# Expert and attention projections of a vision transformer split into column tiles of 32, with separate waits and a mask added by TensorE

## The chip, the cores and the metric

The kernel runs on all 8 NeuronCores of one Trainium2 chip (two dies of four cores). The batch of 16 images is split, two images to a core; the cores exchange nothing. The time is the device time of the slowest core, in microseconds.

## What is computed

A small vision transformer, all in f32, on 51 tokens of 192 features per image (two class tokens and 7 x 7 patches):

```python
h = tokenizer(x)                       # convolutions, Haar wavelet packet, gated mix, norm
h = concat([cls_tok, h])               # 51 tokens
h = h + rwkv(norm(h))                  # layer 0
h = h + ffn(norm(h))                   # layer 1
h = h + attention_24(norm(h))          # layer 2: 8 heads in 3 groups of channels, exp softmax
h = h + switch_moe(norm(h))            # layer 3: 8 experts, silu(x@w1)*(x@w2)@w3, hidden 512, top 1
h = h + attention_12x64(norm(h))       # layer 4: 12 heads of 64
h = h + soft_moe(norm(h))              # layer 5: 4 experts, 256 slots each
h = h + causal_attention(norm(h))      # layer 6: 12 heads of 16, w = where(causal, w, -inf)
h = h + moe_shared_top2(norm(h))       # layer 7: 8 routed experts, hidden 192, and a shared one, hidden 768
```

Every expert is computed for every token and weighted by its gate (zero for those not chosen).

## The kernel before

One program per core, one basic block per engine; the order on each engine is the order in which the code is written, and semaphores carry every dependence between engines. The two images lie side by side: 2 x 51 tokens are 102 moving columns (`tok(...)[:, :, 0:T]`, NT = 102), or 128 with each image padded to 64 (NX = 128). Layers are numbered n = 0 to 7, as in the list above; `att1`, `att2`, `att3` are n = 2, 4, 6, `moe1` and `moe3` are n = 3 and 7, SOFT is n = 5.

Between layers, `normalize_dve` (VectorE, with one Sqrt on ScalarE) writes the normalized tokens `xn` in two halves of the features, `layernorm_pe` turns each half on TensorE into a PSUM bank (L544), ScalarE copies half 0 to `xm[:, 0]` (L519) and VectorE half 1 to `xm[:, 1]` (L532). In the packed layers (2, 3, 4, 6, 7) half 0 holds 128 features and half 1 the last 64 twice, so that two projections can use the row halves 0 to 63 and 64 to 127 at once. All engines then wait on one semaphore, `ln_xt`, for both copies (`xt_ready`). While TensorE has nothing to do, `stay_warm` (L186) lets it multiply zeros in bf16; how many such matmuls stand at each place is in the table `WARM`.

`moe_pe` is the expert stage on TensorE: the router (L1112), then for each expert e `hidden_full` (L1134; gate and up projection on features 0 to 127, each of 4 blocks of 128 weight columns in layer 3, 3 of 128 for a shared expert's half and 2 of 96 for a routed one in layer 7) and `hidden_halves` (L1145; the last 64 features, gate on row half 0, up on row half 1), accumulated in PSUM; ScalarE takes the silu of the gate (L1178), VectorE multiplies it with the up part into `ht` (L1237), and `down_pe` (L1158) projects back. Even experts run full, halves; odd ones halves, full; a down projection stands one expert late between them. VectorE then adds the result with its gate (L1258, L1263); layer 3 ends with a CAST to bf16 (L1270) and one more multiply-add.

`attn_pe` is the attention on TensorE: half pairs (L778) and full blocks (L783) of the q and k projections, 128 weight columns each; copies of q by ScalarE (L930) and k by VectorE (L993); scores (L801, in the first attention L798 and L799), the value projection (L806, L809), softmax on VectorE and ScalarE (mask L1044, max L1046, subtract L1047, exp L945, sum L1051, and in the second attention a multiplication with the inverse sums, L1054), turning of the probabilities (L822), their copies (L948), the weighing of the values (L832, L847, L859) and the output projection (L566). In the first attention the inverse sums are spread over 32 columns by VectorE (L1023), turned by TensorE (L877) and copied by ScalarE (L952). Values are copied by ScalarE (L986).

GpSimd splits the first weights of layer 5's experts into a high and a low part (`soft_pool`: CAST L1455, TENSOR_TENSOR L1457), each when its load has landed; SyncE issues these loads when given down projections of layer 3 are done.

The profile shows two records, and two weight loads, for each f32 matmul.

## Time and profile before

| | us |
|---|---|
| median of 3 runs | 244.1 |
| lowest, highest | 243.34, 244.16 |
| the profiled execution | 243.1 |
| its span on the slowest core (core 1; first to last instruction) | 241.3 |
| spans of the other cores | 239.0 to 241.2 (core 2) |
| TensorE busy on core 1 | 225.1 (93%), of which 50.1 is filler (L186) |
| VectorE, ScalarE, GpSimd busy | 121.1, 99.1, 56.5 |
| layer 3 on TensorE | 80.2 to 114.2 |
| layer 7 on TensorE | 213.9 to 238.0 |

Times within the span are counted from its first instruction, on core 1. TensorE's busy time says little by itself, since it holds the filler; what counts is which engine's work ends each stage. A row of the timeline merges records of one kind that follow each other; its duration runs to the end of the last, whose own duration (about 0.22 to 0.35 us) overlaps the next row, so a pace is taken from start to start.

### The profile page before, as it was taken

What the parts mean: (1) busy time and instruction counts of PE and PEld (TensorE: products, weight loads), DVE (VectorE), ACT (ScalarE), POOL (GpSimd) and SP (SyncE); (2) the same over time, 40 slices, a digit from 0 to 9 for tenths busy, and PEclk for the clock granted to TensorE, in tenths of its full rate; (3) what the DMA queues carried; (4) which work ended last, traced back from release to release, by engine and by line L of the source; (5) the groups of instructions that cost most, each with busy time, mean ns of one, the idle gap of its engine ahead of it and who ended that gap; (6) DMA issues with size and microseconds to landing.
All of it is one profiled execution on the core that took longest, in us unless ns stands there. A gap on an engine that the chain in (4) does not pass through costs nothing.

```text
span 241.3 us, 4644 instructions; the slowest of 8 cores (239.0 to 241.3 us)
## 1 busy us (share of the span) xinstructions
PE 225.1 (93%) x1867; PEld 171.4 (71%) x1867; DVE 121.1 (50%) x340; ACT 99.1 (41%) x195; POOL 56.5 (23%) x76
## 2 busy tenths in 40 slices
PE   7999999799999999999798999989999899999794
PEld 3686658386777899999484656976877567669793
DVE  1867866713694522213536449694343344363633
ACT  2634136273096601004325458765335122572113
POOL 5898940800000400076493000000000010000000
PEclk9999999999889999999999999999999999999999
DMA  4999999995000663699994093000000000000000
GB/s 109 256 257 222 383 314 326 341 334 213 5 0 3 183 234 109 185 268 252 270 275 130 11 279 152 3 0 3 0 0 3 0 3 0 3 0 3 0 3 13
DMA packets 9622, 31.03 MB, mean 129 GB/s; under 512 B 1744, under 2 KB 3100, under 8 KB 9248
## 3 DMA queue, kind: packets, MB, share of 16 engines
q1 hardware_dynamic: 9456, 30.14, 42.7%
q10 hardware_dynamic: 144, 0.59, 0.7%
q8 instruction: 15, 0.25, 0.4%
q14 instruction: 7, 0.06, 0.1%
HBM read 30.64 MB, written 0.08 MB: 127 GB/s over the span
## 4 chain that ended last, share of the span: by engine, by line
PE 74%; DVE 15%; DMA 3%; issue 2%; ACT 2%; SPq 1%; DVEq 0%; ACTq 0%
PE ps L1134 9%; PE ps L186 9%; PE ps L1158 7%; PE ps L1145 5%; PE ps L1375 5%; PE ps L1395 4%; DMA early<-in_pl_w 3%; PE ps L783 3%; PE ps L566 3%; PE ps L1364 2%; DVE early L405 2%; PE ps L1365 2%; PE ps L822 2%; PE ps L778 2%; PE ps L1332 2%
## 5 line engine op out<-in xcount | busy, mean ns | idle before, releaser
L186 PE MATMUL ps<-idle 128*128 128x512 bf16 x191 | 50.1, 393 | 1.3 <-POOL idle L1685 1.3
L186 PEld LDWEIGHTS ps<-idle 128*128 128x128 bf16 x191 | 19.1, 103 | 18.8 <-issue 3.8
L181 ACT ACT_TABLE_LOAD x21 | 26.9, 1283 | 1.1 <-PEq L1913 0.7
L1178 ACT ACTIVATE early<-ps 128x408 f32<-128x408 f32 (+2 forms) x18 | 7.6, 423 | 39.3 <-PE ps L1145 30.3
L1134 PE MATMUL ps<-xm,big_w 128*128 128x102 f32 (+1 forms) x192 | 23.2, 270 | 0.0
L1237 DVE TENSOR_TENSOR ht<-early,ps 128x408 f32<-128x408 f32 (+2 forms) x18 | 8.5, 471 | 28.6 <-ACT early L1178 19.7
L1134 PEld LDWEIGHTS ps<-xm,big_w 128*128 128x128 f32 (+1 forms) x192 | 21.5, 182 | 0.8
L1158 PE MATMUL ps<-big_w,ht 128*128 128x192 f32 (+1 forms) x96 | 18.4, 331 | 1.3 <-DVE ht L1237 1.3
L1711 POOL MEMSET early<- 128x384 f32 x1 | 0.4, 418 | 68.8 <-DVE xn L510 68.8
L1158 PEld LDWEIGHTS ps<-big_w,ht 128*128 128x128 f32 (+1 forms) x96 | 15.3, 190 | 1.6 <-DVE ht L1237 1.5
L387 POOL TENSOR_SCALAR early<-ident,vec 96x96 f32<-96x96 f32 x27 | 14.3, 547 | 3.3 <-DMA ident<-in_ident 3.3
L1457 POOL TENSOR_TENSOR soft_w_low<-big_w,soft_w_high 97x1536 fp32r<-97x1536 f32 x4 | 13.7, 3436 | 0.3
L515 ACT ACTIVATE std<-mv,eps 128x1 f32<-128x1 f32 x9 | 2.6, 294 | 24.3 <-DVE mv L484 24.1
L1455 POOL CAST soft_w_high<-big_w 97x1536 fp32r<-97x1536 f32 x4 | 5.8, 1462 | 27.0 <-DMA big_w<-in_soft_w 23.8
L1364 PE MATMUL ps<-xw,dispatch_high 128*128 128x384 f32 x32 | 11.4, 357 | 0.8 <-issue 0.8
L1145 PE MATMUL ps<-xm,big_w 64*128 64x102 f32 (+1 forms) x192 | 11.9, 270 | 0.0
L1145 PEld LDWEIGHTS ps<-xm,big_w 64*128 64x128 f32 (+1 forms) x192 | 10.5, 178 | 1.7 <-issue 1.6
L1365 PE MATMUL ps<-xw,dispatch_low 128*128 128x384 f32 x32 | 10.8, 338 | 0.0
L1565 DVE TENSOR_TENSOR xw<-ps,xw 64x768 fp32r<-64x768 f32 x8 | 7.6, 955 | 4.7 <-ACT xw L1490 4.6
L405 DVE SCALAR_TENSOR_TENSOR early<-early,vec 96x98 f32<-96x98 f32 x35 | 9.4, 334 | 0.0
L1490 ACT ACTIVATE xw<-ps 64x768 fp32r<-64x768 f32 x8 | 6.4, 803 | 7.2 <-PE ps L1353 7.1
L1395 PEld LDWEIGHTS ps<-big_w,ht 128*128 128x128 f32 x48 | 7.7, 190 | 2.3 <-DVE ht L1576 2.3
(256 smaller groups left out, 421.0 us busy)
## 6 DMA issues: line engine op xcount, KB each, us to landing
big_w<-in_m_up SPq DMA_DIRECT2D x8, 768.0 KB, 19.9
big_w<-in_soft_w SPq DMA_DIRECT2D x8, 576.0 KB
big_w<-in_m_down SPq DMA_DIRECT2D x8, 384.0 KB, 21.5
big_w<-in_m_up SPq DMA_DIRECT2D x8, 288.0 KB, 6.5
attn_w<-in_a_qk SPq DMA_DIRECT2D x1, 1152.0 KB, 7.8
big_w<-in_m_down SPq DMA_DIRECT2D x8, 144.0 KB, 8.2
attn_w<-in_m_shared_up SPq DMA_DIRECT2D x1, 1152.0 KB, 8.1
attn_w<-in_a_qk SPq DMA_DIRECT2D x1, 960.0 KB, 15.8
```

The lines of the kernel that those rows point to most:

```text
L181: act.activation(warm[:, c:c + 1], eps[:, :], fn)
L186: pe.matmul(ps[:, bank, :], idle[:, 0:128], idle, start=True, stop=True)
L387: ins = pool.tensor_scalar(diagonal[CONVS.index(name)][:, tap, :], ident[0:DH, 0:DH], w, None, ALU.mult)
L405: ins = v.scalar_tensor_tensor(to, x, w, to, ALU.mult, ALU.add)
L1134: m = pe.matmul(ps[0:rows_, 2 * (e % 2) + w, NT * m4:NT * m4 + NT], up[:, w, rows_ * m4:rows_ * m4 + rows_], tok(xm[:, 0, :])[:, :, 0:T], ...
L1145: m = pe.matmul(ps[0:rows_, 2 * (e % 2) + w, NT * m4:NT * m4 + NT], up[at, 2, rows_ * m4:rows_ * m4 + rows_], tok(xm[at, 1, :])[:, :, 0:T] ...
L1158: m = pe.matmul(ps[:, 4 + e % 2, 0:D], x[:, m4, :], down[:, m4, :], start=m4 == 0, stop=m4 == nc_ - 1)
L1364: pe.matmul(o, dt_hi[b][:, c0:c0 + 128], xw[q % 2][b][:, cols], start=True, stop=False)
L1365: m = pe.matmul(o, dt_lo[b][:, c0:c0 + 128], xw[q % 2][b][:, cols], start=False, stop=True)
L1375: m = pe.matmul(ps[64 * b:64 * b + 64, 6 + part, 0:384], ct[:, 2 * q + sc, TP * b:TP * b + TP], hid[2 * sc + b][:, 384 * part:384 * part + ...
L1395: m = pe.matmul(ps[:, 4, 0:D], ub[:, m6, :], soft_w[q][1][:, m6, :], start=m6 == 0, stop=m6 == 5)
L1457: pool.tensor_tensor(w1_lo[e], soft_w[e][0], w1_hi[e], ALU.subtract).then_inc(SS["w_split"], 1)
```

## The change

- **Column tiles.** In `hidden_full`, `hidden_halves` and the q and k projections, a matmul with 128 weight columns becomes four with 32, each writing its own 32 partitions of the same PSUM columns; with 96 weight columns it becomes three of 32. The moving operand is the same for all of them.
- **Separate waits.** `ln_xt` is split in `ln_xt_act` and `ln_xt_dve`. The work on the half that ScalarE copies waits for the first alone; in layers 2, 4 and 6 that is now half 1, which is normalized and turned first. In the expert stages the first expert's gate projection on half 0 runs ahead of the wait for the other half, and ahead of the router.
- **Third attention.** The causal mask is added by TensorE (`causal`: identity by mask, written into the score banks ahead of the scores), not by VectorE; the value projection stands ahead of the scores and its copies ahead of the exps; the two output halves lie in two banks and are copied by ScalarE and VectorE.
- **Second attention.** The turned probabilities are copied by VectorE, not ScalarE.
- **First attention.** The inverse sums are not spread: TensorE multiplies a column of them, read 32 times, with the identity, in tiles of 32; VectorE copies the last of the six turned banks.
- **GpSimd** waits for the second attention's second set of probabilities (`p_ready`) before the last low part (e = 3).
- **Filler.** 13 counts in `WARM` become smaller, and one (`between`) is new.

```diff
-    "norm": (19, 7, 7, 8, 11, 7, 9, 8), "turned": (1, 1, 2, 3, 2, 2, 2, 2),
+    "norm": (19, 7, 7, 8, 11, 7, 9, 8), "turned": (1, 1, 1, 1, 1, 1, 0, 1),
-    "copies": {"a1": 3, "a2": 3, "a3": 5}, "scores": {"a1": (0, 0, 0, 0), "a2": (0, 0, 0, 0), "a3": (0, 3, 0, 1)}, "softmax": {"a1": 4, "a2": 4, "a3": 5},
-    "turn": {"a2": 3, "a3": 3}, "weigh": {"a1": 0, "a2": 0, "a3": 2},
+    "copies": {"a1": 3, "a2": 3, "a3": 0}, "scores": {"a1": (0, 0, 0, 0), "a2": (0, 0, 0, 0), "a3": (0, 0, 0, 0)}, "softmax": {"a1": 4, "a2": 3, "a3": 3},
+    "between": 1, "turn": {"a2": 3, "a3": 1}, "weigh": {"a1": 0, "a2": 0, "a3": 1},
...
+        def causal(pe, bank):
+            pe.matmul(ps[:, bank, 0:3 * T], ident[:, :], cmask[:, :].unsqueeze(1).to_broadcast([128, 3, T]), start=True,
+                      stop=False)
...
+        def halves_of(n):
+            return (1, 0) if n in (2, 4, 6) else (0, 1)
+        def first_turned(eng, n):
+            eng.wait_ge(S["ln_xt_act"], n + 1)
+        def second_turned(eng, n):
+            eng.wait_ge(S["ln_xt_dve"], n + 1)
...
                 for half in range(2):
                     rows_ = slice(64 * half, 64 * half + 64)
-                    o, x, first = operands(pair[half], rows_, 1)
-                    pe.matmul(o, c.w_qk[rows_, len(c.blocks) + p, :], x, start=first, stop=False)
+                    bank, o, x, first = operands(pair[half], rows_, 1)
+                    for at, n in QK_TILES:
+                        pe.matmul(ps[at:at + n, bank, o], c.w_qk[rows_, len(c.blocks) + p, at:at + n], x, start=first,
+                                  stop=False)
+            if c.tag == "a3":
+                value_halves()
+            second_turned(pe, c.n)
...
+            if c.tag == "a3":
+                causal(pe, 6)
+                causal(pe, 7)
+                value_full().then_inc(c.sems["v_mm"], 1)
...
                     for i in range(n):
-                        m = pe.transpose(ps[:, bank, 128 * i:128 * i + 128],
-                                         c.spread[:, first + i, :, :].rearrange("p j d -> p (j d)"), ident[:, :])
+                        for j in range(4):
+                            head = 4 * (first + i) + j
+                            m = pe.matmul(ps[32 * j:32 * j + 32, bank, 128 * i:128 * i + 128],
+                                          total[:, head:head + 1].to_broadcast([128, 32]), ident[:, :], start=True, stop=True)
...
-                    if c.masked:
-                        causal = cmask[:, :].unsqueeze(1).unsqueeze(2).to_broadcast([128, per_half, c.per, T])
-                        link(v.tensor_tensor(arg, sv, causal, ALU.add))
-                        sv = arg
...
+                if c.tag == "a2":
+                    turned_out(v, c, v.tensor_copy)
...
+        def column_tiles(m):
+            n = 32 if m == 128 else 32
+            return [(at, n) for at in range(0, m, n)]
         def moe_pe(pe, c):
+            def hidden_full(e, first, gate_up=(0, 1)):
+                rows_, nc_, up, _, _ = c.experts[e]
+                for w in gate_up:
+                    for m4 in range(nc_):
+                        for at, n in column_tiles(rows_):
+                            m = pe.matmul(ps[at:at + n, 2 * (e % 2) + w, NT * m4:NT * m4 + NT],
+                                          up[:, w, rows_ * m4 + at:rows_ * m4 + at + n], tok(xm[:, 0, :])[:, :, 0:T],
+                                          start=first and m4 == 0, stop=not first and m4 == nc_ - 1)
...
+            pe.wait_ge(c.loaded[0], c.arrived[0])
+            hidden_full(0, True, (0,))
+            second_turned(pe, c.n)
...
                 for m4 in range(nc_):
                     for w in range(2):
-                        at = slice(64 * w, 64 * w + 64)
-                        m = pe.matmul(ps[0:rows_, 2 * (e % 2) + w, NT * m4:NT * m4 + NT],
-                                      up[at, 2, rows_ * m4:rows_ * m4 + rows_], tok(xm[at, 1, :])[:, :, 0:T],
-                                      start=first and m4 == 0, stop=not first and m4 == nc_ - 1)
+                        half = slice(64 * w, 64 * w + 64)
+                        for at, n in column_tiles(rows_):
+                            m = pe.matmul(ps[at:at + n, 2 * (e % 2) + w, NT * m4:NT * m4 + NT],
+                                          up[half, 2, rows_ * m4 + at:rows_ * m4 + at + n], tok(xm[half, 1, :])[:, :, 0:T],
+                                          start=first and m4 == 0, stop=not first and m4 == nc_ - 1)
...
                 pool.tensor_copy(w1_hi[e], soft_w[e][0]).then_inc(SS["w_split"], 1)
                 pool.wait_ge(SS["w_split"], 2 * e + 1)
+                if e == 3:
+                    pool.wait_ge(att2.sems["p_ready"], 2)
                 pool.tensor_tensor(w1_lo[e], soft_w[e][0], w1_hi[e], ALU.subtract).then_inc(SS["w_split"], 1)
```

**TensorE at the start of layer 3.** A row gives the line, the operation, output and inputs, the output's partitions by columns, and how many stand in a row. Before: filler, router, then expert 0 (full, L1134), the halves of experts 0 and 1 (L1145), expert 1 (full), down projections (L1158) between full projections.

```order
L186 MATMUL ps<-idle 128x512 x3
L1112 MATMUL ps<-wrouter,xm 128x8 x2
L1134 MATMUL ps<-xm,big_w 128x102 x8
L1145 MATMUL ps<-xm,big_w 128x102 x16
L1134 MATMUL ps<-xm,big_w 128x102 x8
L1158 MATMUL ps<-big_w,ht 128x192 x4
L1134 MATMUL ps<-xm,big_w 128x102 x8
L1158 MATMUL ps<-big_w,ht 128x192 x4
L1145 MATMUL ps<-xm,big_w 128x102 x16
```

Now (L1173 full, L1184 router, L1208 halves, L1221 down):

```order
L186 MATMUL ps<-idle 128x512
L1173 MATMUL ps<-xm,big_w 32x102 x16
L1184 MATMUL ps<-wrouter,xm 128x8 x2
L1173 MATMUL ps<-xm,big_w 32x102 x16
L1208 MATMUL ps<-xm,big_w 32x102 x64
L1173 MATMUL ps<-xm,big_w 32x102 x32
L1221 MATMUL ps<-big_w,ht 128x192 x4
L1173 MATMUL ps<-xm,big_w 32x102 x32
L1221 MATMUL ps<-big_w,ht 128x192 x4
L1208 MATMUL ps<-xm,big_w 32x102 x64
```

Four of the eight full matmuls of expert 0, now 16 of 32 columns, stand ahead of the router; the order behind it is the same, with four times as many matmuls of 32 partitions around unchanged down projections.

**ScalarE in the third attention**, from the copy of q to the copy of the output. Before (L945 exp, L986 values, L948 turned probabilities, L960 output):

```order
L930 ACTIVATE early<-ps 128x384 [waits a3_qk_mm]
L945 ACTIVATE early<-early 128x6x51 [waits a3_arg] x2
L986 ACTIVATE early<-ps 64x6x16 [waits a3_v_mm,a3_zeroed]
L986 ACTIVATE early<-ps 64x6x16 x3
L948 ACTIVATE early<-ps 128x384 [waits a3_turn_mm] x2
L960 ACTIVATE ht<-ps 96x256 [waits a3_o_mm]
```

Now (L1038 values, L997 exp, L1001 turned probabilities, L1013 output):

```order
L982 ACTIVATE early<-ps 128x384 [waits a3_qk_mm]
L1038 ACTIVATE early<-ps 64x6x16 [waits a3_v_mm,rows_cleared]
L1038 ACTIVATE early<-ps 64x6x16 x3
L997 ACTIVATE early<-early 128x6x51 [waits a3_arg] x2
L1001 ACTIVATE early<-ps 128x384 [waits a3_turn_mm] x2
L1013 ACTIVATE ht<-ps 96x128 [waits a3_o_mm]
```

The four value copies moved from behind the exps to ahead of them, and the output copy covers one half.

**GpSimd, the last two splits for layer 5** and the first memset of layer 6. Before:

```order
L1455 CAST soft_w_high_52<-big_w 97x1536 [waits ln_xt,soft_loaded2]
L1457 TENSOR_TENSOR soft_w_low_56<-big_w,soft_w_high_52 97x1536 [waits soft_w_split]
L1455 CAST soft_w_high_53<-big_w 97x1536 [waits soft_loaded3]
L1457 TENSOR_TENSOR soft_w_low_57<-big_w,soft_w_high_53 97x1536 [waits soft_w_split]
L1711 MEMSET early 128x384 [waits ln_xn,resid]
```

Now:

```order
L1520 CAST soft_w_high_52<-big_w 97x1536 [waits ln_xt_dve,soft_loaded2]
L1524 TENSOR_TENSOR soft_w_low_56<-big_w,soft_w_high_52 97x1536 [waits soft_w_split]
L1520 CAST soft_w_high_53<-big_w 97x1536 [waits soft_loaded3]
L1524 TENSOR_TENSOR soft_w_low_57<-big_w,soft_w_high_53 97x1536 [waits a2_p_ready,soft_w_split]
L1779 MEMSET early 128x384 [waits ln_xn,resid]
```

The last low part gained a wait for the second attention's probabilities; the memsets for the third attention stay queued behind it.

## Rows read from the trace of the kernel before

**Rows 1.** Page, part 4: the chain that ended last, shares of the span by engine.

```profile
PE 74%; DVE 15%; DMA 3%; issue 2%; ACT 2%; SPq 1%; DVEq 0%; ACTq 0%
```

**Rows 2.** Timeline, TensorE, first experts: start, duration, engine, line, operation, shapes, records.

```profile
87.88 1.93 PE L1134 MATMUL ps<-xm,big_w 128*128 128x102 f32 x16
89.64 1.49 PE L1158 MATMUL ps<-big_w,ht 128*128 128x192 f32 x8
91.06 2.03 PE L1145 MATMUL ps<-xm,big_w 64*128 64x102 f32 x32
93.02 2.03 PE L1134 MATMUL ps<-xm,big_w 128*128 128x102 f32 x16
94.89 1.49 PE L1158 MATMUL ps<-big_w,ht 128*128 128x192 f32 x8
```

**Rows 3.** Timeline, TensorE, last experts, 96 weight columns.

```profile
229.49 0.86 PE L1134 MATMUL ps<-xm,big_w 128*96 128x102 f32 x8
230.19 0.84 PE L1158 MATMUL ps<-big_w,ht 96*128 96x192 f32 x4
```

**Rows 4.** Timeline, TensorE, first attention: turning (L822), weighing (L832), inverses (L877).

```profile
71.72 1.09 PE L822 MATMUL ps<-ident,early 128*128 128x128 f32 x8
72.75 0.65 PE L832 MATMUL ps<-early 128*32 128x64 f32 x32
73.33 0.87 PE L877 MATMUL ps<-ident,early 128*128 128x128 f32 x6
```

**Rows 5.** Timeline, TensorE, second attention: scores, two column tiles of 64.

```profile
124.16 1.42 PE L801 MATMUL ps<-early 64*64 64x51 f32 x48
```

**Rows 6.** Timeline, start of the first experts: the copies and the router.

```profile
79.52 0.28 ACT L519 ACTIVATE xm<-ps 128x128 f32<-128x128 f32 x1 [1.09 <-PE ps L544]
...
79.78 0.29 DVE L532 COPY xm<-ps 128x128 f32<-128x128 f32 x1 [0.42 <-PE ps L544]
...
80.23 0.60 PE L1112 MATMUL ps<-wrouter,xm 128*128 128x8 f32 x4
```

**Rows 7.** Timeline, end of the first experts: GpSimd and VectorE.

```profile
112.56 3.44 POOL L1457 TENSOR_TENSOR soft_w_low<-big_w,soft_w_high 97x1536 fp32r<-97x1536 f32 x1
...
114.83 1.28 DVE L1270 CAST early<-early 128x192 bf16<-128x192 f32 x1
```

**Rows 8.** Timeline, second attention, from the softmax to the weighing.

```profile
125.65 3.43 POOL L1457 TENSOR_TENSOR soft_w_low<-big_w,soft_w_high 97x1536 fp32r<-97x1536 f32 x1
...
127.70 1.72 DVE L1054 TENSOR_TENSOR early<-early,small 128x306 f32<-128x306 f32 x1
...
128.02 1.97 ACT L986 ACTIVATE early<-ps 64x384 f32<-64x384 f32 x4 [0.47 <-PE ps L809]
...
130.06 0.48 DVE L1054 TENSOR_TENSOR early<-early,small 128x306 f32<-128x306 f32 x1
...
131.72 1.44 PE L847 MATMUL ps<-early 64*64 64x64 f32 x48
```

**Rows 9.** Timeline, third attention, from the scores to the weighing.

```profile
202.87 0.48 DVE L1044 TENSOR_TENSOR early<-ps,cmask 128x306 f32<-128x306 f32 x1 [1.96 <-PE ps L801]
...
206.18 1.00 ACT L986 ACTIVATE early<-ps 64x96 f32<-64x96 f32 x4
...
207.21 0.87 ACT L948 ACTIVATE early<-ps 128x384 f32<-128x384 f32 x2
...
207.84 0.89 PE L859 MATMUL ps<-early 128*64 128x32 f32 x24
```

**Rows 10.** Timeline, last experts: first silu, first down projection, the later wait.

```profile
217.27 0.41 ACT L1178 ACTIVATE early<-ps 128x306 f32<-128x306 f32 x1
...
219.03 1.16 PE L1158 MATMUL ps<-attn_w,ht 128*128 128x192 f32 x6
...
226.32 0.92 PE L1158 MATMUL ps<-big_w,ht 96*128 96x192 f32 x4 [1.30 <-DVE ht L1237]
```

**Rows 11.** Windows: length, busy us of each engine (instructions), granted clock, DMA share, GB/s.

```profile
65.00:68.60 3.60, 3.60 (x13) 2.17 (x13) 3.53 (x10) 2.13 (x6) 0.00 (x0) 0.53 0.00 0
```

More of the change, by code:

```diff
@@ L500, in normalize_dve @@
                 link(v.tensor_scalar(rstd[:, :], rstd[:, :], live[:, 1:2], None, ALU.mult))
-            for half in range(2):
+            for half in halves_of(n):
                 if n not in PACKED:
@@ L771, in operands, with value_halves, value_full @@
                 x = xm[rows_, part, :] if kind == "q" else tok(xm[rows_, part, :])[:, :, 0:T]
-                return ps[:, banks[i], n * (i - i0):n * (i - i0) + n], x, i == i0
+                return banks[i], slice(n * (i - i0), n * (i - i0) + n), x, i == i0
+            def value_halves():
+                first = c.tag == "a3"
+                for par in range(2):
+                    rows_ = slice(64 * par, 64 * par + 64)
+                    m = pe.matmul(ps[:, c.v_bank[par], 0:c.vw], xm[rows_, 1, :], c.w_v[rows_, 2, :], start=first,
+                                  stop=not first)
+                return m
+            def value_full():
+                first = c.tag != "a3"
+                for par in range(2):
+                    m = pe.matmul(ps[:, c.v_bank[par], 0:c.vw], xm[:, 0, :], c.w_v[:, par, :], start=first, stop=not first)
+                return m
             for p, pair in enumerate(c.pairs):
@@ L781, in attn_pe @@
                 for block in group:
-                    o, x, _ = operands(block, slice(0, 128), 0)
-                    m = pe.matmul(o, c.w_qk[:, c.blocks.index(block), :], x, start=False, stop=block is group[-1])
+                    _, o, x, _ = operands(block, slice(0, 128), 0)
+                    for at, n in QK_TILES:
+                        m = pe.matmul(ps[at:at + n, bank, o], c.w_qk[:, c.blocks.index(block), at:at + n], x, start=False,
+                                      stop=block is group[-1])
                 m.then_inc(c.sems["qk_mm"], 1)
+            if c.tag == "a3":
+                causal(pe, 6)
+                causal(pe, 7)
+                value_full().then_inc(c.sems["v_mm"], 1)
             stay_warm(pe, WARM["copies"][c.tag], S_BANK)
@@ L801, in attn_pe @@
                             m = pe.matmul(o[:, T * ch:T * ch + T], c.q[at, ch, TP * b:TP * b + TP], ks[:, 0, :],
-                                          start=True, stop=True)
+                                          start=not c.masked, stop=not c.masked or ch == c.nch - 1)
                 m.then_inc(c.sems["s_mm"], 1)
-                stay_warm(pe, WARM["scores"][c.tag][g], 3)
-            for par in range(2):
-                pe.matmul(ps[:, c.v_bank[par], 0:c.vw], xm[:, 0, :], c.w_v[:, par, :], start=True, stop=False)
-            for par in range(2):
-                rows_ = slice(64 * par, 64 * par + 64)
-                m = pe.matmul(ps[:, c.v_bank[par], 0:c.vw], xm[rows_, 1, :], c.w_v[rows_, 2, :], start=False, stop=True)
-            m.then_inc(c.sems["v_mm"], 1)
+                stay_warm(pe, WARM["scores"][c.tag][g], c.fill_banks[0])
+            if c.tag != "a3":
+                value_full()
+                value_halves().then_inc(c.sems["v_mm"], 1)
             if c.tag == "a1":
@@ L895, in attn_pe @@
                     turn(t)
+                    if (c.tag, t) == ("a3", 0):
+                        stay_warm(pe, WARM["between"], c.fill_banks[1])
                 stay_warm(pe, WARM["turn"][c.tag], c.fill_banks[1])
@@ L967, in turned_out @@
             for u0 in range(0, c.units, c.fill):
-                for u in range(u0, u0 + c.fill, 4):
+                for u in range(u0, min(u0 + c.fill, 20), 4):
                     nu = min(4, u0 + c.fill - u)
@@ L994, in attn_dve @@
             ins.then_inc(c.sems["k_ev"], 1)
-            v.wait_ge(c.sems["zeroed"], 1)
-            bmax, mx, total = small[:, 32:72], small[:, 72:96], small[:, 96:120]
+            v.wait_ge(S["rows_cleared"], c.cleared)
             if c.tag == "a1":
@@ L1128, in hidden @@
                     hidden_full(e, False)
-            def hidden_full(e, first):
-                rows_, nc_, up, _, _ = c.experts[e]
-                for w in range(2):
-                    for m4 in range(nc_):
-                        m = pe.matmul(ps[0:rows_, 2 * (e % 2) + w, NT * m4:NT * m4 + NT],
-                                      up[:, w, rows_ * m4:rows_ * m4 + rows_], tok(xm[:, 0, :])[:, :, 0:T],
-                                      start=first and m4 == 0, stop=not first and m4 == nc_ - 1)
-                    if not first:
-                        m.then_inc(c.sems["hid_mm"], 1)
             def hidden_halves(e, first):
@@ L1143, in hidden_halves @@
                     for w in range(2):
-                        at = slice(64 * w, 64 * w + 64)
-                        m = pe.matmul(ps[0:rows_, 2 * (e % 2) + w, NT * m4:NT * m4 + NT],
-                                      up[at, 2, rows_ * m4:rows_ * m4 + rows_], tok(xm[at, 1, :])[:, :, 0:T],
-                                      start=first and m4 == 0, stop=not first and m4 == nc_ - 1)
+                        half = slice(64 * w, 64 * w + 64)
[3 more added lines that the diff above has]
+                                          start=first and m4 == 0, stop=not first and m4 == nc_ - 1)
                         if not first and m4 == nc_ - 1:
```

103 lines of the change are left out of this document (62 added, 41 removed).

## The prediction

> **What bounds the kernel now.** I read the page's chain first: the work that ended last is 74% TensorE and 15% VectorE [rows 1], so a microsecond off TensorE counts wherever TensorE stands in that chain, and one off VectorE counts in the softmax parts. Then the timeline, stage by stage, of core 1, the slowest. The first expert stage (80.2 to 114.2 us) is TensorE without a gap. An f32 matmul leaves two records, so eight projections of 128 weight columns are the "x16" of L1134. Behind a down projection they hold TensorE for 1.76 us, 0.110 each; two row halves (L1145, x32) run side by side in 1.96, one pair per 0.110 plus a change of shape [rows 2]. With 96 weight columns and the same 102 moving columns a record takes 0.70/8 = 0.0875 [rows 3]. So with 128 columns it is the weights that set the pace, and with 96 the moving stream. The attention softmaxes and layernorms are chains through VectorE and ScalarE, where TensorE runs filler (L186).
>
> **Column tiles.** The row nearest to the new form is L832: 128 rows by 32 weight columns, four PSUM quadrants in turn, 32 records of 64 moving columns [rows 4]. To the next row are 0.58 us; less one change of shape (0.15, below) that is 0.43 for eight groups of four, 0.054 a group, which is 64/102 of 0.0875 (0.055). So four tiles share one stream, and a group of four should take 0.0875 where one record took 0.110: 0.0225 saved. With 96 columns (three tiles) nothing is saved, as the stream is the bound already, nor with 128 moving columns (0.0875 x 128/102 = 0.11). The halves become eight tiles (two row halves by four). No row shows that; I take the stream again (0.0875, 0.0225 saved). The other end is the pace at which small records of two column tiles follow each other, (1.42 - 0.22)/47 = 0.026 [rows 5], 0.21 for eight. I lean to the near end, since L832 already goes at 0.0135 per record, and eight of those are 0.11.
>
> **Shape changes, which the edit adds.** L822 (full) lasts 1.03 to the first L832 (32 columns) for eight records of 0.11, 0.15 over; L877 behind L832 is six of these in 0.87, less the 0.06 by which such rows overlap the next, again 0.15 over [rows 4]. A change costs about 0.15 us; the row-half changes of rows 2 give 0.11 and 0.20, which are my bounds. Before, down projections and full projections had one shape; now every step between them is a change. The Trainium skill (TensorEngine Tiling (Array Packing), Key Properties) says that changing the tiling mode drains TensorE, and the trace agrees with the 0.15 above; this rule speaks against the change, most where 96 columns gain nothing.
>
> **First experts (layer 3), -2.85 us on TensorE.** Full projections: 8 experts x 8 matmuls x 2 records = 128 groups, halves 64: 192 x 0.0225 = -4.3. New changes: two around the router, two in the first pair of experts, three in each middle pair, two in the last: 12 x 0.15 = +1.8. The first four matmuls run ahead of the second wait, on what ScalarE copied by 79.80; before, the router began at 80.23 behind the VectorE copy and filler [rows 6]: -0.35. The router moves 0.5 later, its softmax and the table load with it, but the first down projection had 2 us of other work ahead; I count 0.2 of the above as lost there, and it is within the rounding. **Not all of it arrives.** The stage ends on VectorE: the bf16 CAST L1270 started at 114.83 and took 1.28 us, ending 0.11 behind GpSimd's TENSOR_TENSOR L1457 (112.56 + 3.44 = 116.00) [rows 7]. It waited for GpSimd. That GpSimd pass starts when a weight load lands, and the load is issued on the fourth down projection, by which TensorE has gained only some 1.7. So the CAST could start near 111.8, but GpSimd would end near 114.3 and hold it until then: the stage gives -1.6, not -2.85.
>
> **Second attention (layer 4), -1.4.** The same collision stands at 127.70: L1054 takes 1.72, and 0.48 the second time, since L1457 runs 125.65 to 129.08 [rows 8]. The change holds back that last GpSimd pass until both L1054 are done: -1.25. Its result is wanted only by the last expert of layer 5, so the delay is free. Next in line are ScalarE's value copies (L986, to 129.99), after which the weighing (L847, now 131.72) may start; with the second set of copies on VectorE directly behind L1054, 130.1 to 130.5 fits. Projection: 12 key groups x 0.0225 = -0.27, given back half by the change back to filler: -0.15.
>
> **Third attention (layer 6), -1.95.** The mask goes to TensorE as matmuls that take the place of filler, and frees VectorE of two adds of 0.48 [rows 9]; the filler between the score groups goes, and the values are made and copied (L986, 1.00 us, between exp and the turned copies) before the exps. All scores are then there by 203.5; VectorE needs two passes of 0.48 for each half, so the second half is ready near 204.8, its exp ends near 205.3 (about 206.2 now), the turned copies start there and not at 207.21, and the weighing begins near 206.0 and not 207.84: -1.8. One of two fillers less and the two output copies on two engines: -0.25. The scores start no earlier, since mask and values fill the time of the dropped filler; I take +0.1 for three more changes.
>
> **First attention (layer 2), +0.1.** Fourteen key groups: -0.3; change back to filler +0.15; the inverses become 24 small matmuls (48 records of 128 columns, 12 groups of 0.11 = 1.3 us, where L877 took 0.81 with its changes); the first 16 release ScalarE 0.25 later. **Separate waits**: at layers 2, 4 and 5 TensorE starts behind the ScalarE copy and not the VectorE copy, 0.25 earlier as at 79.80 against 80.07 [rows 6]: -0.75. Layers 0 and 1 sit behind filler: nothing.
>
> **Last experts (layer 7), +0.9.** Until the first down projection TensorE gains over 1 us, but that projection waits for silu, which waits for the router and a table load (L1178 at 217.27) [rows 10]. The router starts 0.45 later than now, so silu is ready near 217.7, its product near 218.7, and the projection, now at 219.03, starts near there with its shape change: -0.45. Two more changes to the third expert's halves: +0.3. The wait of 1.30 behind VectorE at 226.32 [rows 10] swallows those in the next stretch, and then come seven more in three pairs of 96 columns that save nothing: 7 x 0.15 = +1.05.
>
> **Sum.** -1.6 - 1.4 - 1.95 + 0.1 - 0.75 + 0.9 = -4.7 us. The profiled execution took 243.1 (span 241.3 and 1.8 around it), the median of the runs is 244.1; so 238.4 for such an execution and **239.4** for the median. About 0.5% (1.2 us) can be told from no change.
>
> **Rivals.**
> 1. The CAST is not caught: GpSimd's pass starts behind it, or ends earlier than I put it. For: the load's landing is a guess, 1.7 us of shift or 1. Against: the pass now ends 1.2 behind the CAST's start, and TensorE gains more on it than the load does. Core 1 would gain 1 us more than -2.85, but core 2, now at 241.2, then sets the end with -2.85 where -1.6 was counted: 238.1. Chance 0.17.
> 2. The groups of eight cost 0.11 (0.0135 per record). Layer 3 loses 64 x 0.0225 = 1.4, largely behind the CAST's wait, the shared experts 0.3: 240.0. Chance 0.12.
> 3. **Slower**: TensorE can't start small records faster than 0.026 apart [rows 5], and L832's pace holds only for a short burst. A group of four then costs 0.104, one of eight 0.21: layer 3 +7, layer 7 +5, the halves of the attentions (28 groups) +2.8, less 4 for the rest: 255. It decides from about 0.0185 per record, where the sum is zero. Against: eight even groups in L832, with no slowing. Chance 0.09. The Trainium skill (TensorE: Matmul & The Clock Gate, "Wait — 56ns, not 53.3ns?") has starts never closer than about 25 ns; by that it would be this case, and L832 speaks against it.
> 4. A change of shape costs 0.3. There are 12 more in layer 3, about 10 in layer 7 on the path and 5 in the attentions; 1.3 of it hides behind the CAST: +2.7, 242.1. Chance 0.09.
> 5. The clock: at 65.0 to 68.6 the granted clock was 0.53 (the 1.2 GHz level in most of it) after thin score matmuls [rows 11]. If removing fillers puts such a stretch of 3.6 us into an expert stage, TensorE does half as much in it: +1.7, 241.1. Chance 0.05.
> My own case keeps 0.48.
>
> **Range.** 237.2 (rival 1 with changes at 0.11) to 242.2 (rival 4); it leaves out rival 3 and the tails. Faster by over 0.5% (under 242.9): 0.84; within: 0.07; slower: 0.09.
>
> **What would show it.** L1134's successor: 32-column records of a full projection in 1.40 + 0.15 per 64; the halves' 128 records of two experts in 1.4 (or 1.8, or 3.3). Down projections behind them with 0.15 ahead. In layer 3 the CAST again over 0.3 us, ending with L1457's successor. No DVE row of 1.7 in the second attention; the weighing there 1.3 closer to the scores. In the third no add with cmask. In layer 7 routed pairs of 4.25 us where 3.8 stood. It is wrong if the halves run slower than full projections per column, or if layer 7 costs more than layer 3 gives.

## The result, and the profile after

The changed kernel takes **263.5 us** (median; 262.1 to 265.4) against 244.1 of before: 1.078 times as long, 95% interval 1.074 to 1.082. The prediction was 239.4. Line numbers from here on are those of the changed kernel: L1173 and L1208 are the up projections (L1134 and L1145 before), L1221 the down projection, L827 and L850 the q, k projections and the scores of layer 4, L1333 the bf16 CAST and L1524 GpSimd's subtraction. The page of the slowest core (0; span 261.5, execution 263.3 us), to be read beside [rows 1]: busy times, the slices for TensorE and its clock, the queue that brings instructions, the chain.

```profile
PE 229.3 (88%) x3383; PEld 172.1 (66%) x3399; DVE 119.2 (46%) x339; ACT 97.5 (37%) x192; POOL 55.7 (21%) x76
...
PE   7898899799999499659599699988999989899894
...
PEclk9999999999599779986889799999999999999999
...
q8 instruction: 27, 0.44, 0.8%
...
PE 71%; DVE 15%; issue 8%; DMA 2%; ACT 2%; SPq 0%; DVEq 0%; ACTq 0%
```

TensorE has 3383 matmul records where the page of before has 1867, the instruction queue 27 packets (16 KB each) where it has 15, and "issue", time in which nothing that the profile shows was waited for, is 8% of the chain and not 2%. Where it lies is shown by the timeline of TensorE through the first experts (layer 3), answering to [rows 2]:

```profile
84.38 1.50 PE L1208 MATMUL ps<-xm,big_w 64*32 64x102 f32 x102
...
89.56 0.91 PE L1208 MATMUL ps<-xm,big_w 64*32 64x102 f32 x26 [3.67 <-issue]
...
90.40 2.95 PE L1173 MATMUL ps<-xm,big_w 128*32 128x102 f32 x64
...
93.28 2.54 PE L1221 MATMUL ps<-big_w,ht 128*128 128x192 f32 x8
...
97.28 1.57 PE L1221 MATMUL ps<-big_w,ht 128*128 128x192 f32 x8
98.78 1.86 PE L1208 MATMUL ps<-xm,big_w 64*32 64x102 f32 x128
100.57 1.61 PE L1173 MATMUL ps<-xm,big_w 128*32 128x102 f32 x64
102.11 1.57 PE L1221 MATMUL ps<-big_w,ht 128*128 128x192 f32 x8
```

TensorE stops in the middle of one loop, after 102 of 128 equal records, for 3.7 us. It does so four times in layer 3 of this core and once in the scores of layer 4. Behind four of the five the clock is down for a while (behind that of 107.6 us it stays up): the same 64 records of L1173 take 2.88 us from start to start at 90.40 and 1.54 at 100.57. The windows before, in and behind the first stop (length, busy of PE, PEld, DVE, ACT, POOL, granted clock, DMA share, GB/s), and after them, in a fence of its own, layer 7's rows that answer to [rows 3]:

```profile
82.00:85.60 3.60, 3.60 (x168) 3.18 (x171) 1.46 (x8) 2.46 (x4) 2.39 (x7) 1.00 0.82 223
85.60:89.60 4.00, 0.33 (x27) 0.10 (x13) 1.35 (x6) 1.12 (x3) 0.00 (x0) 0.86 0.90 344
89.60:93.30 3.70, 3.70 (x91) 3.10 (x90) 0.00 (x0) 0.51 (x1) 0.00 (x0) 0.50 0.15 60
```

```profile
241.97 0.90 PE L1173 MATMUL ps<-xm,big_w 128*32 128x102 f32 x24
242.80 0.92 PE L1221 MATMUL ps<-big_w,ht 96*128 96x192 f32 x4
243.65 0.90 PE L1173 MATMUL ps<-xm,big_w 128*32 128x102 f32 x24
```

The clock was at full speed (2.4 GHz) up to the stop, fell within it (0.86 over its 4 us) and was at the lower level (0.50, 1.2 GHz) behind it: the fall comes with the stop and is not what starts it.

**The stops have an address.** Below, TensorE's instructions are counted from the start of the kernel (its matmuls, its weight loads and the 81 of its sequencer that the trace has; "records" here and in the expectations), in the order of their starts. For each core: where a gap of over 2 us in layers 3 and 4 begins, its length from start to start, the count before it.

```
core   gap begins (us) : length (us) : count before it
0       85.64:3.92:1971   107.61:2.83:2995   113.34:3.24:3251   126.25:3.46:3763   143.21:2.88:4273
4       83.30:5.30:1979                      109.44:4.06:3259   122.83:3.79:3771   141.46:4.26:4283
2       83.28:4.37:1979                      108.23:5.16:3259   122.52:4.25:3771   141.28:3.43:4283
```

They are multiples of 256 apart, on all cores (core 0's last is two short, as some records can be missing). One packet of the instruction queue has 16384 bytes, and 27 of them came for the 6863 of core 0, one per 256 (such a stretch of 256 records is a piece, below); each of the stops listed ends 1.2 to 1.6 us after such a packet has landed (on core 0 that of 87.38 to 88.34 us, for the stop that ends at 89.56). The Trainium skill (Advanced Engine Details and Errata, ISA Cache) has cache lines of 16 KB, 256 instructions, for the sequencers, and two of them; the distance of 256 agrees with it.

### The profile page after: what moved, and what is told of

Read it like the earlier page. It is cut to its first block, busy times and chain, and to the rows that moved or that the text cites. A ratio compares the mean times of both kernels' runs of the same rounds, so it can differ in the third digit from the quotient of the medians.

```text
span 261.5 us, 7694 instructions; the slowest of 8 cores (253.6 to 261.5 us)
## 1 busy us (share of the span) xinstructions
PE 229.3 (88%) x3383; PEld 172.1 (66%) x3399; DVE 119.2 (46%) x339; ACT 97.5 (37%) x192; POOL 55.7 (21%) x76
## 4 chain that ended last, share of the span: by engine, by line
PE 71%; DVE 15%; issue 8%; DMA 2%; ACT 2%; SPq 0%; DVEq 0%; ACTq 0%
PE ps L1221 9%; PE ps L1173 8%; PE ps L186 7%; PE ps L1440 4%; PE ps L1208 4%; PE ps L1460 3%; PE ps L585 2%; PE ps L1429 2%; DMA ident<-in_ident 2%; PE ps L827 2%; DVE early L405 2%; PE ps L1430 2%; PE ps L809 2%; PE ps L868 1%; PE ps L1397 1%
## 5 line engine op out<-in xcount | busy, mean ns | idle before, releaser
L186 PE MATMUL ps<-idle 128*128 128x512 bf16 x153 | 41.6, 397 | 3.0 <-POOL idle L1753 1.3
L186 PEld LDWEIGHTS ps<-idle 128*128 128x128 bf16 x169 | 16.8, 103 | 17.7 <-issue 3.8
L1221 PE MATMUL ps<-big_w,ht 128*128 128x192 f32 (+1 forms) x96 | 23.2, 387 | 4.0 <-issue 2.9
L1173 PE MATMUL ps<-xm,big_w 128*32 128x102 f32 x704 | 23.7, 278 | 3.2 <-issue 3.2
L1173 PEld LDWEIGHTS ps<-xm,big_w 128*32 128x32 f32 x704 | 19.3, 122 | 6.9 <-issue 6.5
L1221 PEld LDWEIGHTS ps<-big_w,ht 128*128 128x128 f32 (+1 forms) x96 | 18.5, 224 | 6.9 <-issue 5.7
L1208 PE MATMUL ps<-xm,big_w 64*32 64x102 f32 x704 | 11.9, 257 | 6.3 <-issue 6.3
L1524 POOL TENSOR_TENSOR soft_w_low<-big_w,soft_w_high 97x1536 fp32r<-97x1536 f32 x4 | 13.7, 3436 | 6.4 <-DVE early L1101 6.2
L1208 PEld LDWEIGHTS ps<-xm,big_w 64*32 64x32 f32 x704 | 9.5, 107 | 8.4 <-issue 8.4
L515 ACT ACTIVATE std<-mv,eps 128x1 f32<-128x1 f32 x9 | 2.6, 294 | 28.6 <-DVE mv L484 28.6
```

Source lines behind the costliest of these rows:

```text
L186: pe.matmul(ps[:, bank, :], idle[:, 0:128], idle, start=True, stop=True)
L1173: m = pe.matmul(ps[at:at + n, 2 * (e % 2) + w, NT * m4:NT * m4 + NT], up[:, w, rows_ * m4 + at:rows_ * m4 + at + n], tok(xm[:, 0, :])[:, : ...
L1208: m = pe.matmul(ps[at:at + n, 2 * (e % 2) + w, NT * m4:NT * m4 + NT], up[half, 2, rows_ * m4 + at:rows_ * m4 + at + n], tok(xm[half, 1, :] ...
L1221: m = pe.matmul(ps[:, 4 + e % 2, 0:D], x[:, m4, :], down[:, m4, :], start=m4 == 0, stop=m4 == nc_ - 1)
L1524: pool.tensor_tensor(w1_lo[e], soft_w[e][0], w1_hi[e], ALU.subtract).then_inc(SS["w_split"], 1)
```

## Experiments

Two explanations stand against each other. By supply, TensorE uses up a piece before the next one has come. By geometry, the column tiles, or some place in the program, make it stop.

**All tiles taken back**, every other edit kept:

```diff
-        QK_TILES = [(at, 32) for at in range(0, 128, 32)]
+        QK_TILES = [(0, 128)]
...
-            n = 32 if m == 128 else 32
+            n = m
```

> The changed kernel with every projection written whole again (128 weight columns in one matmul; 96 where there are 96), all its other edits kept. The changed kernel took 263.5 us and its TensorE stood still five times for 2.8 to 3.9 us in layers 3 and 4 of core 0, with nothing to wait for that the trace shows. Supply theory (TensorE eats its instructions faster than they are fetched, because there are four times as many): with 1867 instead of 3383 matmul records no gap over 2 us is left between 60 and 200 us, and the time is that of before less what the other edits give, 244.1 - 1.25 (layer 4) - 1.95 (layer 6) - 0.75 (separate waits) + 0.3 (router behind a projection) = 240.5 us, 239.5 to 241.5. Geometry theory (column tiles stop the engine by their shape): the same time here. Other-edits theory (a wait or the mask matmuls cost the 20 us, the tiles don't): the gaps stay and the time is over 255 us.

Measured 240.0 us, ratio 0.984 (0.980 to 0.987), and no gap of the kind on any core. The tiles alone cost 23.5 us, and the other edits give 4.1 us. The table has every kernel by layer: median over the eight cores of the time from one layernorm's Sqrt on ScalarE (L515) to the next, the last column to the core's end.

```
                         layer 2    3      4      5      6    7 to end   us (median)
before                    22.46  38.06  19.48  59.93  15.30  29.44      244.1
changed                   23.28  55.58  21.70  59.67  13.23  30.39      263.5
all whole                 22.56  37.78  18.00  59.68  13.10  29.25      240.0
layer 3 whole             22.67  37.78  22.94  59.68  13.23  30.37      245.7
64 in layer 3             22.22  35.88  21.58  59.68  13.23  30.37      245.7
no loads in layer 3       22.27  37.92  (waits for weights)             260.3
64 wherever 128           22.30  37.63  17.67  59.69  13.23  29.30      241.1
64 in layer 3 only        22.75  35.78  18.00  59.68  13.10  29.25      238.0
  and loads later, 64 in 4  22.44  40.62  19.27  59.68  13.10  29.24    244.5
64 in 3 and 4, split later  22.88  34.89  18.50  59.68  13.10  29.24    237.6
```

**Layer 3 alone whole**, the tiles of 32 kept in layers 2, 4, 6 and 7:

```diff
-            n = 32 if m == 128 else 32
+            n = m if c is moe1 else 32
```

> The changed kernel with the expert up projections of layer 3 alone written whole (the four-fold tiles stay in the q, k projections of layers 2, 4, 6 and in layer 7). Supply theory and geometry theory: the gaps of layer 3 go, and that at the start of layer 4 as well by the supply theory, since it came at the end of the same run of instructions (the record number of every gap is a multiple of 256 behind the first, give or take 14); the geometry theory keeps it (2.9 us at 143 us, in layer 4). So supply 240.5 + 0.9 (layer 7, as the prediction had it) - 0.3 (layers 4 and 6) = 241.1 us, geometry 243.5 to 245 us.

Measured 245.7, ratio 1.006 (1.004 to 1.008). By supply I had expected 241.1, with the stop of layer 4 gone like those of layer 3, and by geometry 243.5 to 245; it is above both. The stop of layer 4 stayed, on all eight cores, for 2.4 to 3.6 us (median 3.15), and costs 4.9 us of layer 4 (22.94 for 18.00), the rest being the clock. On its own that speaks for a place that stops TensorE. But layer 3 has 1536 records less here, 6 x 256, so the piece boundary fell on the same instruction as before, 2747 for 4283. And the stop is in the scores L850, which the change did not touch, right behind the 384 records of the q, k projections (core 5):

```profile
118.56 1.55 PE L817 MATMUL ps<-xm,attn_w 64*32 64x128 f32 x96
120.04 2.57 PE L827 MATMUL ps<-xm,attn_w 128*32 128x102 f32 x96
...
123.29 0.66 PE L850 MATMUL ps<-early 64*64 64x51 f32 x14
127.37 1.68 PE L850 MATMUL ps<-early 64*64 64x51 f32 x34 [3.42 <-issue]
```

The piece of 256 records that ended there had lasted 4.06 us.

**The stream shifted.** This run tells instruction supply from a place in the program: 80 records more ahead of layer 1.

```diff
-            stay_warm(pe, WARM["rwkv"])
+            stay_warm(pe, WARM["rwkv"] - 8)
+            for _ in range(48):
+                pe.matmul(ps[:, 3, 0:16], idle[:, 0:128], idle[:, 0:16], start=True, stop=True)
```

> The changed kernel with 80 records more in TensorE's stream ahead of layer 1: of the 20 idle matmuls at line L650 8 are taken away, and 48 small ones (16 columns of zeros) put there, 40 matmuls and 40 weight loads more. Nothing behind them is touched. Supply theory: the stream is fetched in pieces of 256 instructions, so the gaps of layers 3 and 4 begin again behind records 1979, 3259, 3771 and 4283 (8 less on the cores that have 16 records fewer), counted from the start of the kernel, and so 80 records earlier in the program: the first of them in line L1208 behind some 60 matmuls instead of 102. Any theory by which a place in the program makes TensorE stop (a shape, a bank, a wait): the gaps stay at their places, behind records 2059, 3339, 3851 and 4363. The time is within 6 us of the changed kernel's 263.5, since the shortest pieces shift too.

Measured 265.2 us. On all eight cores it stops for 2.3 us and more behind records 1979, 3259, 3771 and 4283 (up to 9 less on the cores with a shorter stream), at the same counts and so at other places of the program. Two boundaries that had no stop of 1 us before now have one, since other instructions fill the pieces ahead of them: 2747 (1.4 to 2.2 us on all eight cores, not expected) and 2235 (2.2 on core 2, 1.1 on core 4); those of up to 2.8 us behind 3003 are gone. All are multiples of 256 apart. Core 7 of the changed kernel and then of this one (whose L1210 is L1208):

```profile
83.82 1.50 PE L1208 MATMUL ps<-xm,big_w 64*32 64x102 f32 x102
90.30 0.91 PE L1208 MATMUL ps<-xm,big_w 64*32 64x102 f32 x26 [4.97 <-issue]
```

```profile
82.94 1.01 PE L1210 MATMUL ps<-xm,big_w 64*32 64x102 f32 x62
...
88.87 1.86 PE L1210 MATMUL ps<-xm,big_w 64*32 64x102 f32 x66 [4.92 <-issue]
```

The stop moved 40 matmuls forward, as many as were put in. The stops belong to the stream and its pieces, and to no shape, bank or wait.

**No weight loads beside layer 3**: SyncE waits for its eighth down projection first.

```diff
-            attention_weights(att2)
-            sp.wait_ge(moe1.sems["down_mm"], 1)
+            sp.wait_ge(moe1.sems["down_mm"], 8)
+            attention_weights(att2)
```

> The changed kernel with the weight loads that run beside layer 3 (layer 4's attention weights, phi and the weights of layer 5) held back until the eighth down projection of layer 3, everything else as it is. Only layer 3 is to be read, since layer 4 now waits for its weights. Supply theory with the load as part of the cause (an instruction fetch waits behind weight packets in the DMA engines): the four gaps of 2.8 to 3.9 us in layer 3 go or fall under 1 us each, and the layer takes 34 to 40 us instead of 52. Supply theory by rate alone (the fetch is too slow whatever else is moved): at least three of the four gaps stay at over 2 us. Geometry theory: all four stay as they are.

Layer 3 takes 37.92 us for 55.58, with the same instructions on TensorE, and the clock stays at full speed. The first stop is 0.36 us long on core 0 (2.8 to 5.3 in the changed kernel), two later ones 0.70 and 1.28 from start to start (the rows give the idle time behind the modelled end, 0.38 and 1.03); on other cores the last is up to 1.8, where I had expected all under 1:

```profile
83.07 2.17 PE L1208 MATMUL ps<-xm,big_w 64*32 64x102 f32 x128
...
102.32 0.76 PE L1221 MATMUL ps<-big_w,ht 128*128 128x192 f32 x3
103.45 1.08 PE L1221 MATMUL ps<-big_w,ht 128*128 128x192 f32 x5 [0.38 <-issue]
...
109.23 1.32 PE L1173 MATMUL ps<-xm,big_w 128*32 128x102 f32 x49
111.58 0.56 PE L1173 MATMUL ps<-xm,big_w 128*32 128x102 f32 x15 [1.03 <-issue]
```

So both halves of the supply theory hold: the stops begin where the stream is dense, and the loads make them long. Set beside each other over all cores, the time in which a piece was used up (from the start of its first record to that of its last), and the gap behind it:

```
                          piece used up in    gap behind it
no loads (layer 3)        1.98                0.1 to 0.5
                          2.22                1.0 to 1.8
                          2.90                0.45 to 1.05
                          3.40 and more       none over 0.1
with loads (changed)      1.98                2.8 to 5.3
                          2.22 to 2.90        3.0 to 5.7
                          3.40 to 4.06        over 1 in 12 of 32, up to 4.3
                          4.51, 4.68          1.8, 1.0 (both core 7)
                          5.41 to 7.45        none over 0.1
with loads (shifted)      1.88 to 3.06        1.4 to 5.2
                          3.59 to 4.19        0.1 to 1.1
with loads (64 wherever)  6.33 to 6.41        0.8 to 3.8 on 7 of 8 cores
with loads (loads later)  6.87                1.5 to 2.3 on all 8 cores
all whole, before         9.5 and more        none but waits for other engines
```

Without loads the next piece could be used some 3.2 to 4.0 us after the one ahead of it was begun, so that pieces of 3.40 us and more ran on without a gap. (The piece of 1.98 is an exception: there it was 2.05 to 2.5.) With loads queued it was 4.7 to 10.2 us where there was a gap of over 1 us, and 3.6 to 8.2 in the shifted kernel. So the loads can make it long and do not always do so; why one core waited longer than another was not tried.

**Loads put beside layer 7**, which has tiles but no transfers:

```diff
+            sp.wait_ge(S["resid"], att3.n + 1)
+            for i in range(3):
+                sp.dma_start(att2.w_qk, a["a2_qk"]).then_inc(S["again"], 16)
+                sp.wait_ge(S["again"], 16 * (i + 1))
```

> The changed kernel (tiles of 32 everywhere) with three loads of layer 4's attention weights, 1152 KB each, done again one after the other beside layer 7, into the place that these weights had and that nobody reads any more. Layer 7 has column tiles and no gap over 1.1 us so far, and nearly no transfers. Supply theory with the load as part of the cause: one to three gaps over 1.5 us on most cores, with no release in the trace, each at a record number that is a multiple of 256 behind the gaps of layers 3 and 4 (6065, 6321, 6577 on core 0, give or take 14), and layer 7 takes 32 to 37 us instead of 30.4. Geometry theory, and supply by rate alone: no new gap, layer 7 within 0.3 us of 30.4 up to the last add to h.

The expectation failed: layer 7 took 30.45 us for 30.39, with no new gap, though the DMA share rose to 0.48 (core 0, this kernel, then the changed one):

```profile
226.00:247.00 21.00, 19.39 (x518) 14.88 (x517) 10.15 (x42) 6.14 (x16) 0.00 (x0) 1.00 0.48 171
```

```profile
235.00:256.00 21.00, 19.45 (x549) 15.50 (x536) 9.47 (x38) 4.77 (x13) 0.00 (x0) 1.00 0.01 3
```

Its pieces last 4.55 us and more, since groups of three tiles are longer per record and down projections stand between them; and one load at a time delayed the packets little: they had landed 3.1 us after a piece was begun, at the latest, and with the 1.4 us that followed, that was just in time (core 1; its piece lasted 4.56). In layer 3 three or more loads are queued at once, and the DMA share in the first stop was 0.90. So a load of this kind does nothing to pieces of 4.55 us; how much of the delay in layer 3 is the depth of the queue, and how much the higher share, stays open.

**Tiles of 64 in layer 3**, half the instructions with the same changes of shape:

```diff
-            n = 32 if m == 128 else 32
+            n = 64 if c is moe1 else 32
```

> The changed kernel with layer 3's up projections as two tiles of 64 weight columns instead of four of 32: half as many instructions in layer 3, the same number of changes of shape. Supply theory: an instruction fetch brings 256 instructions, which last twice as long, so at most one of the five gaps is left, 239 to 246 us. Geometry theory: the changes of shape are the same in number, so the gaps stay, 255 us or more.

Measured 245.7, ratio 1.004 (1.000 to 1.008), nearly all of it layer 4's stop, as above. Layer 3 itself is 1.9 us shorter than whole, and no stop in it is over 1.3 us, with as many changes of shape as before. The geometry is not at fault. Its pairs of experts follow each other in 7.66 us (core 3):

```profile
89.73 1.57 PE L1221 MATMUL ps<-big_w,ht 128*128 128x192 f32 x8
91.23 1.63 PE L1208 MATMUL ps<-xm,big_w 64*64 64x102 f32 x64
92.79 1.62 PE L1173 MATMUL ps<-xm,big_w 128*64 128x102 f32 x32
...
97.39 1.57 PE L1221 MATMUL ps<-big_w,ht 128*128 128x192 f32 x8
```
One step further, 64 wherever the projection has 128 (first), and 64 in layer 3 only:

```diff
-        QK_TILES = [(at, 32) for at in range(0, 128, 32)]
+        QK_TILES = [(0, 64), (64, 64)]
-            n = 32 if m == 128 else 32
+            n = 64 if m == 128 else m
```

```diff
+        QK_TILES = [(0, 128)]
+            n = 64 if c is moe1 else m
```

> The changed kernel with two tiles of 64 weight columns wherever the whole projection has 128 (q, k projections of layers 2, 4 and 6, layer 3, the shared experts of layer 7), and whole projections where it has 96. With tiles of 64 in layer 3 alone, that layer took 35.9 us against 37.8 whole, and the kernel with all projections whole 240.0 us; two experts' up and down projections came every 7.66 us against 8.33 whole and 7.99 with tiles of 32. Supply theory (only the density of instructions beside weight loads does harm): layer 4 has 96 records of q, k projections less than with tiles of 32, so it takes 18 to 19 us instead of 21.6, layer 7 29.0 to 29.3; in all 240.0 - 1.9 - 0.2 = 237.9 us, 237 to 240. If 64-wide tiles in layer 4 still outrun the supply, layer 4 takes 20 us or more and the time is 240 to 242 us.

> The changed kernel with two tiles of 64 weight columns in layer 3 and every other projection whole. Supply theory: layer 3 35.9 us (37.8 whole), layer 4 18.0 us and layer 7 29.25 us as with all projections whole, 240.0 - 1.9 = 238.1 us, 237.3 to 239. The alternative is that layer 3 owed its gain to cores without a stall by luck and loses it here: 239.5 to 240.5 us.

Measured 241.1 (ratio 0.991, 0.988 to 0.994), above the 237 to 240 that I expected, and 238.0 (0.978, 0.975 to 0.982), as expected. The first has the time of its rival (240 to 242) but not its cause, a layer 4 of 20 us and more: its layer 4 was 17.67 us. It missed in layer 3. It has 80 records more in layer 2 than the other kernel, so its boundaries fall earlier, one of them at 84 us behind a piece of 6.4 us; six cores stopped there for 1.0 to 3.8 us, while layer 4's weights came in. That the place of this boundary made the difference is read from the traces and was not tried by itself.

Then the loads were moved away from that place, in the kernel with 64 in layer 3 only, with tiles of 64 in layer 4 besides:

```diff
-            attention_weights(att2)
             sp.wait_ge(moe1.sems["down_mm"], 1)
+            attention_weights(att2)
```

> As the kernel with tiles of 64 in layer 3 only (238.0 us), with two more edits: the q, k projections of layer 4 also as tiles of 64 (layer 4 took 17.7 us with them against 18.0 whole), and layer 4's attention weights loaded behind the first down projection of layer 3 instead of at its start, so that no weights move while TensorE goes through the first pieces of layer 3, where the gaps of up to 3.8 us at 84 us lay. Supply theory with the load as part: layer 3 takes 34.9 us on every core (34.9 to 37.1 before), layer 4 17.7, the time 236.8 to 237.6 us. Otherwise, if the later loads hold up phi and layer 5's weights and GpSimd's split behind them, or bring the gap at a later piece, 238 to 240 us.

Measured 244.5, 1.002 (0.999 to 1.005), above both of the ranges expected. The loads, packed into less time, brought gaps of 1.5 to 2.3 us at 107 us, and put GpSimd's L1524 wholly over the CAST at the end of layer 3, the collision of [rows 7] (core 4):

```profile
116.04 3.42 POOL L1524 TENSOR_TENSOR soft_w_low<-big_w,soft_w_high 97x1536 fp32r<-97x1536 f32 x1
...
116.50 3.08 DVE L1333 CAST early<-early 128x192 bf16<-128x192 f32 x1
```

The other way round, that subtraction held back until layer 4 has begun, and the loads as they were:

```diff
                 pool.wait_ge(SS["w_split"], 2 * e + 1)
+                if e == 1:
+                    second_turned(pool, 4)
```

> As the kernel with tiles of 64 in layer 3 only (238.0 us; layer 3 took 34.9 to 37.1 us on its eight cores), with two more edits: the q, k projections of layer 4 as tiles of 64 too (17.7 instead of 18.0 us), and GpSimd's second subtraction (TENSOR_TENSOR L1524) held back until layer 4's second turned half is copied, so that it no longer lies over VectorE's CAST L1333 at the end of layer 3, which then took up to 1.58 us instead of 0.26. If the catching of the CAST is what spreads layer 3: CAST 0.26 us on every core, layer 3 34.9 to 35.6 us, 0.3 + 0.7 us less in all, 237.0 us (236.3 to 237.8). If the spread is late instructions instead, layer 3 stays at up to 37 us and the time at 237.4 to 238.3 us.

Measured **237.6 us**, ratio 0.975 (0.970 to 0.980), the lowest here. The CAST took 0.26 us on all cores and layer 3 34.9 on six of eight, so the CAST was most of its spread. But GpSimd's next subtraction and CAST now lie over layer 4's two L1101 (0.77 and 1.01 us for 0.48), and layer 4 takes 18.50 us, not 17.7: some of the gain went there. To the 238.0 of 64 in layer 3 only it is a small step, and the two intervals overlap.

## Why the prediction was wrong

**The step that failed** is the one that costed the tiles from the pace of L832, "a group of four should take 0.0875 where one record took 0.110", and took it for the whole stage, with no term for where four times as many instructions come from. L832 is 32 records long and, like every group in the trace of before, lies in a piece of 256 that lasts 10 us or more, so no row that I read could show a supply limit. What did show was that packets of instructions came one per 256 records; I had no step on them. The price of that: in layer 3 of core 0 four stops, 13.5 us together, and the clock at half behind three of them.

- **Layer 3**, -1.6 forecast, +17.5 measured. Where nothing stops TensorE, a full projection of 64 matmul records takes 1.53 to 1.54 from start to start (1.55 forecast). Halves take 1.73 for 128 (91.25 to 92.98 in the kernel without loads; 1.79 in the row at 98.78 above), where sixteen groups at my 0.0875 and one change of 0.15 give 1.55 and rival 2's 0.11 gives 1.91: halfway between. This term was mis-sized too. A pair of experts is then 7.81 us (86.71 to 94.52 there) against 8.33 whole (90.35 to 98.68 with all whole): 2.1 us for four pairs where the step had 2.85. Even without loads short stops ate all of that: 37.92 for 37.78.
- **The CAST** and GpSimd: not caught in the changed kernel (0.26 us), as layer 3 ended 20 us later. The mechanism itself held where layer 3 was short, up to 1.58 us with 64 in layer 3 only, and 3.08 above. But the 1.28 us that I read on core 1 was no rule: in the kernel before, six of eight cores had 0.26 to 0.29 (core 5 had 0.80), and with all projections whole the CAST took 0.26 to 0.33.
- **Layer 4**: -1.4 forecast, 19.48 to 18.00 without tiles, L1101 at 0.48 both times, no row of 1.7. With them the stop and the clock made it 21.70.
- **Layer 6**: -1.95 forecast, -2.07 measured. **Layer 2**: +0.1 forecast, and +0.1 measured with all projections whole, where the forecast's terms for the tiles are missing; with tiles of 32 the kernels, equal up to there, have medians of 22.2 to 23.3, so this sum was not tested. **Separate waits**: layer 5 gave 0.25 as forecast; those of layers 3 and 4 are in their own differences.
- **Layer 7**: +0.9 forecast, +0.95 measured, but not by its terms. Whole it takes 29.25, 0.2 less than before; so tiles of 32 cost 1.14 where I had 0.45 of gain and 1.35 of changes, and the router behind a projection costs nothing that shows. That the number came out is luck in part.
- **Rival 3**, my only slower case, had the direction and, at 255, 10.9 of the 19.4 us lost, by luck, since its mechanism was wrong: records follow each other at 1.79/128 = 0.014 us and are not held to 0.026. The Trainium skill's start distance of about 25 ns (TensorE: Matmul & The Clock Gate, "Wait — 56ns, not 53.3ns?") is not what bounds tiles in this trace. **Rival 5**, the clock, came about, but behind the stops.

## What to carry to other kernels

A change that makes one instruction into four has to be costed per 256 instructions as well: here TensorE ran on where such a piece lasted 9.5 us or more, stood still by 0.45 to 1.8 us where it lasted 2.2 to 2.9 us with no transfers, and could stand still at up to 6.9 us where weight loads were queued. Two tiles of 64 columns gained more than four of 32 at half the instructions (a pair of experts in 7.66 us, not 7.81), so try the coarser split first, and only where the stream is sparse around it. A stop labelled "issue" in the middle of a loop, with an instruction packet landing just before its end, points to this; shifting the stream by a few dozen records tells it from a place in the program.

## What had not been expected of the hardware

- TensorE's stream came in packets of 16 KB, each taking 0.9 to 2.5 us in the changed kernel, and stops of 1 to 5.7 us began exactly at their boundaries. From the start of one piece to the next being usable it was mostly 3.2 to 4.0 us in quiet, and up to 10.2 us (6.41 + 3.82) with weight loads queued.
- Behind stops of 3 to 5.7 us the granted clock was at 0.50 for some 3 to 7 us, counted from within the stop; so a stop cost about 1.5 times its length (4.9 us of layer 4 for a median of 3.15).
- Sixteen groups of two row halves by four tiles of 32 columns took 1.73 us, the same work as two tiles of 64 columns 1.56, and whole 1.97.
- VectorE's CAST lasted here until GpSimd's TENSOR_TENSOR had ended: 3.08 us instead of 0.26 where it began 0.46 us behind it.
